# A mixture-of-experts kernel: row tiles gathered by GpSimd with a row address for every partition, in place of loads by SyncE from registers

## What was changed

The addresses `src` become one row number per partition and slot (block start plus partition number) instead of one block start per slot. The chain that makes them runs on 128 partitions instead of one. GpSimd gathers the 23 tiles with indirect transfers at the start of the expert phase, ahead of its four additions of `x` and `y`. SyncE loads no rows, and waits for the weight chunk before, ahead of issuing the next. With `SUB = 128`, `NQ` is 1, `FILLS` is 8 and `NSLOT` stays 23, so the new inner loops over `j` on TensorE run once. The dummy rows now all hold the token number 2048, and the scatter's spare addresses add the partition number from a constant instead; they come out the same.

```diff
+SUB = 128
+NQ = P // SUB
+NSLOT = -(-((2 * NB * S + NE * (SUB - 1)) // SUB) // NQ)
+FILLS = NB * S // SUB
...
-                nc.vector.tensor_scalar(g["src"], tile_row, float(P), None, ALU.mult)
+                nc.vector.tensor_scalar(g["src"], tile_row, float(SUB), con[:, C_ROW:C_ROW + 1], ALU.mult, ALU.add)
...
         @block.sync
         def _(sp):
-            first = [sp.value_load(g["src"][0:1, t:t + 1], min_val=0, max_val=(NXS - 1) * P) for t in range(2)]
-            sp.wait_ge(g["sent"][lay.n], NB * 2 * TS * 16)
-            for t in range(NSLOT):
-                r = first[t] if t < 2 else sp.value_load(g["src"][0:1, t:t + 1], min_val=0, max_val=(NXS - 1) * P)
-                sp.dma_start(acc[:, t, :], g["xs_dram"][lay.n][bass.ds(r, P), :]).then_inc(row_in[t], 16)
             if lay.n == 0:
                 fetch_keys(sp, 0)
                 fetch_keys(sp, 1)
             for c in range(1, C):
                 if c >= 2:
                     sp.wait_ge(dn_mm, (c - 1) * NSLOT)
+                sp.wait_ge(loaded, 16 * c)
                 sp.dma_start(ring[:, c % 2 * CHUNK_W:(c % 2 + 1) * CHUNK_W], g["wm_in"][lay.n][c]).then_inc(loaded, 16)
...
         @block.gpsimd
         def _(pool):
+            pool.wait_ge(g["sent"][lay.n], NB * 2 * TS * 16)
+            for t in range(NSLOT):
+                nc.gpsimd.indirect_dma_start(acc[:, t, :], None, g["xs_dram"][lay.n],
+                                             bass.IndirectOffsetOnAxis(ap=g["src"][:, t:t + 1], axis=0)).then_inc(row_in[t], 16)
             for q in range(NT // 2):
                 both = slice(2 * q, 2 * q + 2)
                 nc.gpsimd.tensor_tensor(x[:, both, :], x[:, both, :], y[:, both, :], ALU.add).then_inc(summed, 1)
...
-            "src": sb("src", [1, NSLOT], I32)[:],
+            "src": sb("src", [P, NSLOT], U32)[:],
```

More of the change, by code:

```diff
@@ L42 @@
 CF = 256
-NSLOT = (2 * NB * S + NE * (P - 1)) // P
+SUB = 128
+NQ = P // SUB
+NSLOT = -(-((2 * NB * S + NE * (SUB - 1)) // SUB) // NQ)
+FILLS = NB * S // SUB
 EW = KB * 2 * CF + CF // P * D
@@ L81 @@
 C_ID, C_TRI, C_ONE, C_MASK, C_COS, C_SIN = 0, 128, 256, 384, 640, 896
-C_GM, C_IOTA, C_THR, C_TILE, C_HALF, C_M1, C_M2, C_EROW, C_TOK, C_DUM, C_END = (
-    1152, 1156, 1164, 1172, 1196, 1212, 1213, 1214, 1222, 1238, 1239)
+C_GM, C_IOTA, C_THR, C_TILE, C_HALF, C_M1, C_M2, C_EROW, C_TOK, C_DUM, C_ROW, C_END = (
+    1152, 1156, 1164, 1196, 1220, 1236, 1237, 1238, 1246, 1270, 1271, 1272)
 W_N, W_G, W_GAM, W_END = 0, 8, 40, 41
@@ L105, in constants @@
     c[:, C_IOTA:C_IOTA + NE] = np.arange(NE)
-    c[:, C_THR:C_THR + NT] = P * np.arange(NT)
-    c[:, C_TILE:C_TILE + 24] = np.arange(24)
+    c[:, C_THR:C_THR + FILLS] = SUB * np.arange(FILLS)
+    c[:, C_TILE:C_TILE + NSLOT] = NQ * np.arange(NSLOT) + np.arange(P)[:, None] // SUB
     c[:, C_HALF:C_HALF + 2 * NT] = -0.5
     c[:, C_EROW:C_EROW + NE] = NB * S * np.arange(NE)
-    c[:, C_TOK:C_TOK + 2 * NT] = P * np.arange(2 * NT) + np.arange(P)[:, None]
-    c[:, C_DUM] = 2 * NB * S + np.arange(P)
+    c[:, C_TOK:C_TOK + 24] = P * np.arange(24) + np.arange(P)[:, None]
+    c[:, C_DUM] = 2 * NB * S
+    c[:, C_ROW] = np.arange(P) % SUB
     return c
@@ L379, in front_phase @@
     count = scratch(f"{tag}_count", [P, NE])
[L380 to L388, removed]
+    fills = scratch(f"{tag}_fills", [P, NE, FILLS])
+    tiles = scratch(f"{tag}_tiles", [P, NE])
+    end = scratch(f"{tag}_end", [P, NE])
+    passed = scratch(f"{tag}_passed", [P, NSLOT, NE])
+    skipped = scratch(f"{tag}_skipped", [P, NSLOT, NE])
+    expert = scratch(f"{tag}_expert", [P, NSLOT])
+    begun = scratch(f"{tag}_begun", [P, NSLOT])
+    tile_row = scratch(f"{tag}_tile_row", [P, NSLOT])
+    capped = scratch(f"{tag}_capped", [P, NSLOT])
     gap = scratch(f"{tag}_gap", [P, 3, NT])
@@ L1131, in then @@
                     dve.wait_ge(tail, n)
-                thr = con[0:1, C_THR:C_THR + NT].rearrange("p (o k) -> p o k", o=1).to_broadcast([1, NE, NT])
-                iota = con[0:1, C_TILE:C_TILE + NSLOT]
+                thr = con[:, C_THR:C_THR + FILLS].rearrange("p (o k) -> p o k", o=1).to_broadcast([P, NE, FILLS])
+                iota = con[:, C_TILE:C_TILE + NSLOT]
                 dve.wait_ge(count_mm, 1)
                 then(nc.vector.tensor_copy(count, psS[0][:, 0:NE]))
-                then(nc.vector.tensor_tensor(fills, count[0:1].rearrange("p (e o) -> p e o", o=1).to_broadcast([1, NE, NT]), thr, ALU.is_gt))
+                then(nc.vector.tensor_tensor(fills, count.rearrange("p (e o) -> p e o", o=1).to_broadcast([P, NE, FILLS]), thr, ALU.is_gt))
                 then(nc.vector.tensor_reduce(tiles, fills, AX_X, ALU.add))
[L1139 to L1142, removed]
+                then(nc.vector.tensor_tensor_scan(end, con[:, C_ONE:C_ONE + NE], tiles, 0.0, ALU.mult, ALU.add))
+                then(nc.vector.tensor_tensor(passed, end.rearrange("p (o e) -> p o e", o=1).to_broadcast([P, NSLOT, NE]),
+                                             iota.rearrange("p (t o) -> p t o", o=1).to_broadcast([P, NSLOT, NE]), ALU.is_le))
+                then(nc.vector.tensor_tensor(skipped, passed, tiles.rearrange("p (o e) -> p o e", o=1).to_broadcast([P, NSLOT, NE]),
                                              ALU.mult))
@@ L1146, in slots @@
                 then(nc.vector.tensor_tensor(begun, iota, begun, ALU.subtract))
-                then(nc.vector.scalar_tensor_tensor(out=tile_row, in0=expert, scalar=float(NB * S // P), in1=begun, op0=ALU.mult, op1=ALU.add))
-                nc.vector.tensor_scalar(g["src"], tile_row, float(P), None, ALU.mult)
+                then(nc.vector.scalar_tensor_tensor(out=tile_row, in0=expert, scalar=float(FILLS), in1=begun, op0=ALU.mult, op1=ALU.add))
+                nc.vector.tensor_scalar(g["src"], tile_row, float(SUB), con[:, C_ROW:C_ROW + 1], ALU.mult, ALU.add)
                 then(nc.vector.tensor_scalar(capped, expert, float(NE - 1), None, ALU.min))
@@ L1343, in hidden @@
                 c, t = divmod(s, NSLOT)
-                at[s] = nc.tensor.value_load(g["offs"][0:1, t:t + 1], min_val=0, max_val=(NE - 1) * EW)
+                at[s] = [nc.tensor.value_load(g["offs"][j * SUB:j * SUB + 1, t:t + 1], min_val=0, max_val=(NE - 1) * EW)
+                         for j in range(NQ)]
                 if t == 0:
@@ L1351, in hidden @@
                 for k in range(KB):
-                    w = at[s] + (c % 2 * CHUNK_W + k * 2 * CF)
-                    mm = nc.tensor.matmul(psH[s % 2][:], xsT[:, t, k, :], ring[:, bass.ds(w, 2 * CF)],
-                                          start=(k == 0), stop=(k == KB - 1))
+                    for j in range(NQ):
+                        w, rows = at[s][j] + (c % 2 * CHUNK_W + k * 2 * CF), slice(j * SUB, (j + 1) * SUB)
+                        mm = nc.tensor.matmul(psH[s % 2][rows, :], xsT[:, t, k, rows], ring[:, bass.ds(w, 2 * CF)],
+                                              start=(k == 0), stop=(k == KB - 1))
                 mm.then_inc(up_mm, 1)
@@ L1370, in down @@
                 for k in range(FB):
-                    w = at[s] + (c % 2 * CHUNK_W + KB * 2 * CF + k * D)
-                    mm = nc.tensor.matmul(psD[s % 2][:, 0:D], hidT[s % 2][:, k, :], ring[:, bass.ds(w, D)],
-                                          start=(k == 0), stop=(k == FB - 1))
+                    for j in range(NQ):
+                        w, rows = at[s][j] + (c % 2 * CHUNK_W + KB * 2 * CF + k * D), slice(j * SUB, (j + 1) * SUB)
+                        mm = nc.tensor.matmul(psD[s % 2][rows, 0:D], hidT[s % 2][:, k, rows], ring[:, bass.ds(w, D)],
+                                              start=(k == 0), stop=(k == FB - 1))
                 mm.then_inc(dn_mm, 1)
@@ L1444, in _ @@
                     ids = acc[:, :, D:XW].rearrange("p t o -> p (t o)")
-                    nc.vector.scalar_tensor_tensor(out=spare, in0=ids, scalar=float(2 * NB * S), in1=con[:, C_TILE:C_TILE + NSLOT],
+                    nc.vector.scalar_tensor_tensor(out=spare, in0=ids, scalar=float(2 * NB * S), in1=con[:, C_TOK:C_TOK + NSLOT],
                                                    op0=ALU.is_ge, op1=ALU.mult).then_inc(home_ok, 1)
                     dve.wait_ge(home_ok, 1)
-                    nc.vector.scalar_tensor_tensor(out=home, in0=spare, scalar=float(P), in1=ids,
+                    nc.vector.scalar_tensor_tensor(out=home, in0=spare, scalar=1.0, in1=ids,
                                                    op0=ALU.mult, op1=ALU.add).then_inc(home_ok, 1)
@@ L1805, in program @@
             "wgt": sb("wgt", [P, 3, NT]),
-            "offs": sb("offs", [1, NSLOT], I32)[:],
-            "src": sb("src", [1, NSLOT], I32)[:],
+            "offs": sb("offs", [P, NSLOT], I32)[:],
+            "src": sb("src", [P, NSLOT], U32)[:],
             "x_in": x_in, "ctx_t_in": ctx_t, "ctx_tok_in": ctx_tok, "ctx_rep_in": ctx_rep, "wqk_in": wqk,
```

## The program it belongs to

```python
t = h.reshape(-1, hd)                            # 1024 tokens, 256 wide
probs = softmax(t @ gate_w)
topw, topi = top_k(probs, 2)                     # two of eight experts
topw = topw / sum(topw)
combine = zeros((T, E)).at[arange(T)[:, None], topi].add(topw)
up = einsum('th,ehf->etf', t, w1)                # F = 512 in layer 0, 1024 in layer 1
gated = relu(up) * einsum('th,ehf->etf', t, w3)  # silu in layer 0
down = einsum('etf,efh->eth', gated, w2)
out = einsum('eth,te->th', down, combine)
```

## The kernel as it stood

| | before |
|---|---|
| time, median of 3 runs | 1280.38 us (1280.28 to 1284.96) |
| the profiled execution, time / span | 1280.61 us / 1278.8 us |
| mean granted TensorE clock | 0.934 of full speed |
| TensorE matmul busy | 1091.6 us (85%) |
| VectorE / ScalarE / GpSimd busy | 702.9 / 630.4 / 399.5 us |
| expert phases in the span | about 337 to 490 us, and 992 to 1279 us |

### Profiler output for the unedited kernel

The page is one execution under the profiler, slowest core; times in us unless marked ns, Lnnn a source line. Parts: engine busy times, 40 slices in busy tenths (PEclk is TensorE's granted clock), DMA queues, the critical chain, the costliest instruction groups (busy, mean ns, idle before and its releaser), DMA issues. The chain is left out here.

```text
span 1278.8 us, 22416 instructions
## 1 busy us (share of the span) xinstructions
PE 1091.6 (85%) x6440; PEld 757.4 (59%) x6440; DVE 702.9 (55%) x2492; ACT 630.4 (49%) x1801; POOL 399.5 (31%) x590
## 2 busy tenths in 40 slices
PE   3569999898399990699958999999995899999994
PEld 1558778797266550244436777777774566666652
DVE  5899988673224445788755647455553123332323
ACT  6235545454244330788866677676774342222221
POOL 4274555543200332332206344344353100000132
PEclk9989999999699995599979999999998899999997
DMA  9970000004271213511000000000014434040013
GB/s 326 296 198 2 1 18 1 18 25 191 63 310 52 104 66 106 203 63 49 25 0 2 1 2 19 2 2 18 2 36 196 145 149 198 1 193 5 17 46 131
DMA packets 44714, 104.89 MB, mean 82 GB/s; under 512 B 3456, under 2 KB 38080, under 8 KB 41920
## 3 DMA queue, kind: packets, MB, share of 16 engines
q1 hardware_dynamic: 40864, 93.33, 20.8%
q0 software_dynamic: 3744, 10.24, 2.3%
HBM read 67.03 MB, written 32.33 MB: 78 GB/s over the span
## 5 line engine op out<-in xcount | busy, mean ns | idle before, releaser
L1353 PE MATMUL bank<-ring,e_xsT 128*128 x552 | 263.4, 600 | 0.7 <-ACT e_xsT L1394 0.7
L696 ACT ACTIVATE a_p<-a_p,a_nmax 128x128 f32<-128x128 f32 (+1 forms) x384 | 170.1, 444 | 168.5 <-DVE a_nmax L1064 168.2
L845 POOL TENSOR_TENSOR a_p<-a_p,a_rinv 128x256 f32<-128x256 f32 x192 | 154.7, 826 | 242.7 <-DVE a_rinv L1072 242.5
L1427 DVE TENSOR_TENSOR e_hid<-e_up,bank 128x256 f32<-128x256 f32 x138 | 58.1, 421 | 238.1 <-ACT e_up L1401 179.9
L1401 ACT ACTIVATE e_up<-bank 128x256 f32<-128x256 f32 x138 | 52.9, 383 | 267.6 <-PE bank L1353 267.5
L1327 POOL DMA_INDIRECT ys<-rows,e_home x46 | 44.2, 960 | 361.5 <-DVE rows L1436 360.6
L1353 PEld LDWEIGHTS bank<-ring,e_xsT 128*128 128x128 f32 x552 | 105.1, 192 | 76.8 <-issue 70.1
L1064 DVE CUSTOM_DVE_ANT_0 a_p<-bank,con 128x128 f32<-128x128 f32 (+1 forms) x384 | 115.8, 353 | 47.9 <-issue 47.6
L1372 PE MATMUL bank<-ring,e_hidT 128*128 x552 | 141.8, 380 | 0.0
L535 PE MATMUL bank<-a_yb,whi_qkv 128*128 128x256 f32 x640 | 135.6, 308 | 7.1 <-DVE a_yb L1024 4.5
L535 PEld LDWEIGHTS bank<-a_yb,whi_qkv 128*128 128x128 f32 x640 | 103.8, 196 | 31.4 <-issue 23.3
(11 more groups left out here) (205 smaller groups left out, 1928.4 us busy)
## 6 DMA issues: line engine op xcount, KB each, us to landing
ring<-wm SPq DMA_DIRECT2D x6, 6144.0 KB, 18.2
xs<-g_zero SPq DMA_DIRECT2D x2, 9252.0 KB, 60.5
wraw<-wa SPq DMA_DIRECT2D x10, 1024.0 KB, 11.8
rows<-xs SPq DMA_DIRECT2D x46, 128.5 KB, 2.0
k_rep<-ctx_rep SPq DMA_DIRECT2D x4, 1024.0 KB, 5.3
ring<-ys SPq DMA_DIRECT2D x16, 256.0 KB, 5.4
x_xslot<-x_xq SPq DMA_DIRECT2D x16, 256.0 KB, 2.6
keys<-k_part SPq DMA_DIRECT2D x4, 512.0 KB, 2.6
```

The costliest lines, as they stand in the source:

```text
L696: nc.scalar.activation(p, p, ACT.Exp, scale=-1.0, bias=nmax[u % 3][:, k:k + 1], accum_out=total[u % 3][:, k:k + 1]).then_inc(expd, 1)
L845: nc.gpsimd.tensor_tensor(p, p, r[:, :, k:k + 1].to_broadcast([P, 2, n]), ALU.mult).then_inc(p_ok, 1)
L1353: mm = nc.tensor.matmul(psH[s % 2][:], xsT[:, t, k, :], ring[:, bass.ds(w, 2 * CF)], start=(k == 0), stop=(k == KB - 1))
L1427: nc.vector.tensor_tensor(hid[s % 2], up[s % 2], psH[s % 2][:, CF:2 * CF], ALU.mult).then_inc(hid_ok, 1)
```

## A guess before measuring

The prediction took TensorE to bound the kernel where the change acts; 1280 us plus 10 us in layer 1 and 1 us in layer 0 gave 1291 us, range 1278 to 1304 us.

## Measured

Slower: a run takes 2.1% more time than it did.

| | before | after |
|---|---|---|
| time, median | 1280.33 us | 1308.08 us (1307.43 to 1309.47) |
| ratio, 95% interval | | 1.021 (1.0194 to 1.0226): slower, clear of the noise, by about 2% |
| profiled execution's span | 1278.8 us | 1306.8 us |
| TensorE matmul busy | 1091.6 us | 1092.9 us |
| first result copied, layer 0 (start) | 351.3 us | 364.5 us |

TensorE does the same work. At the first mark the changed kernel is 13.2 us late, at the second 27.8 us, and its span is 28.0 us longer. GpSimd's last scatter ahead of layer 1's expert phase lies between the marks and is 14.7 us late. So the first tiles of layer 0 cost 13.2 us, the stretch from there to layer 1's expert phase 1.5 us, the first tiles of layer 1 another 13.1 us, and the rest of the program adds 0.2 us.

A forecast was written before the change was run, and what follows sets the result against it.

The forecast's parts named there:

- what bounds the stage: Expert phases: TensorE bounds, waiting once for the first row tile, then working without pause at about 3.05 us a step.
- GpSimd's pitch of 1.26 us: Gathers: 0.96 us per indirect transfer plus 0.3 us between them, well under the 3.05 us tile step.
- the first tile would land within 1 us of before: Start of expert phase: undisturbed, the first tile lands within 1 us of where it did; time stays at 1280 us.
- the additions and the addresses on 128 partitions: Four additions, together 4.92 us, are needed only at the end; the DVE address chain is as long as on one partition.
- the engines alternate between the queues: Gathers beside the 6 MB chunk: a gather needs about 3 x 2.3 = 7 us; only two or three land during it.
- The packet itself was taken as 2.3 us: The weight chunk takes 18.4 us in 144 packets: eight of 49 KB, about 2.3 us each, on each of 16 engines.
- The strongest way to the other side: Small packets slip past large ones, the first tile comes a microsecond sooner in each layer, and the kernel takes 1278.5 us.
- layer 0 counted as 1 us: Layer 0's expert phase: the chunk issued beside the first gathers was forecast to lose 1 us.
- two small loads go first and let several tiles through: Layer 0: two small loads precede the chunk and let several tiles through, so the loss was counted as 1 us.
- layer 1 counted as 10 us: Layer 1's expert phase: gathers held back beside the weight chunk were forecast to lose some 10 us.
- five tile steps before and one during the load: Layer 1: TensorE would have done about 15 / 3.05 = 5 tiles by then and does about one; some 10 us lost.

## Review

### Why the prediction was right on the cause and wrong on the size

**The main cause, outright.** The change moves a 6 MB weight load from behind the row tiles to beside the first of them. While both run, the DMA engines take one packet of the load for each packet of the gathers (95 against 89 in 11.4 us of layer 1), and the load's are 49 KB and take 1.8 us each, while the gathers' are 2.9 KB on average. So the first tiles come late and TensorE stands still. VectorE copies each tile's first result; the copy of layer 0's first tile began at 364.5 us in place of 351.3, that of layer 1's last tile at 1099.5 in place of 1071.7. Between the two, GpSimd's last scatter ahead of layer 1's expert phase began at 1002.8 us in place of 988.1, 14.7 us late. So the opening of layer 0's expert phase lost 13.2 us, that of layer 1's 27.8 - 14.7 = 13.1 us, and the attention phase between them 1.5 us, together 27.8 of the 28.0 us in the span. The changed kernel took 1308.08 us against 1280.33 us. With SyncE's key loads and weight load held back until the gathers had landed, and the gathers left with GpSimd, the ratio to the kernel before was 1.0002 (0.999 to 1.0013) in place of 1.021. With the rows loaded by SyncE as before, and only the large loads moved early on ScalarE's queue, it was 1.0253. With the change's gathers and the load as early as the change has it, but cut to 2 KB packets, it was 1.0072.

**What isn't explained: the 1.5 us between the phases.** They arise in 3.4 us of layer 1's attention phase, across which TensorE's lateness grew from 13.1 to 14.6 us and in which the granted clock was 0.50 of full speed, the 1.2 GHz level, and 1.00 in the kernel before; TensorE had stood idle for 2.2 us ahead of it in both. The other three kernels with gathers show the same stretch, the two with row loads by SyncE do not. With one trace of each, whether the change makes it stays open.

**Right: what bounds the stage.** The prediction said that TensorE waits once for the first tile and then never. That was so before (one wait, 12.2 us with the phase change in it, in layer 1). Any later tile that comes more slowly than one per tile step of 3.05 us is a loss, and tiles 2 and 3 of layer 0 were: each came 5.8 us behind the one before it.

**Right: the change's own operations cost next to nothing.** It said that GpSimd's pitch of 1.26 us is enough, that the first tile would land within 1 us of before, and that the additions and the addresses on 128 partitions don't matter. With the large loads held back until the gathers had landed, which leaves all the rest of the change in, the opening of layer 0 lost 1.3 us and that of layer 1 nothing, and the timed ratio, 0.999 to 1.0013, is too coarse to show even that. The 1.3 us go with the second tile: TensorE turns two tiles before its first step, and by GpSimd the second follows 1.3 us behind the first.

**Right: the mechanism.** It argued that the engines alternate between the queues, so that a gather of three packets an engine lets three packets of the chunk pass. In layer 1, 89 packets of the gathers went by beside 95 of the chunk, nearly one for one. The two tiles of layer 0 that came wholly under the chunk came 5.8 us apart, which is some three packets. The packet itself was taken as 2.3 us, from the 18.4 us of the whole transfer; by the engines' busy share before, 56.3% of 27 us for eight packets, it is 1.9 us, and 1.8 us by that share beside the gathers. The Trainium skill, in "DMA: Bandwidth & Descriptors", section "Queues, rings and completion order", says that each DMA engine goes round the queues that have work for it and switches only between packets. The trace and the runs agree: beside 49 KB packets the two gathers that landed in layer 1 took 11.2 and 15.7 us, beside 2 KB packets a gather took 5.9 us (median), with none 2.8 us. The strongest way to the other side, small packets slipping past, did not happen.

**Wrong: layer 0 counted as 1 us; it lost 13.2.** The step that failed was "two small loads go first and let several tiles through". Only two tiles got through.

- The two key loads (2.10 MB in 288 packets, so 8 KB each) let the first gather through only after 6.9 us, where it takes 2.8 undisturbed. With the keys beside the gathers and the chunk behind them, layer 0 lost 6.2 us, against 1.3 with both behind them: the keys cost 4.9 us.
- The chunk then cost 13.2 - 6.2 = 7.0 us, because it holds back every gather behind it, and two tiles are a stock of only two steps. In 1.5 of these 7.0 us TensorE worked and was slow: after a wait of 3.1 us the granted clock fell to 0.51, and the third tile step took 3.39 us in place of 1.88. The prediction had no term for that.
- The split between keys and chunk is good to about 1 us, as the first gather began 0.9 us later in the trace with the keys alone.

**Mis-sized: layer 1 counted as 10 us; its opening lost 13.1.** The forecast counted five tile steps before and one during the load; four steps of 3.05 us are 12.2 us, which it put at some 10. TensorE did no step during the load: the program turns tiles 0 and 1 ahead of the first step, and tile 1 landed 17.0 us after the first gather began (1024.0 - 1007.05), as the chunk ended. The first gather took 11.2 us and not 7. Three packets of 1.9 us and the 2.8 us that an undisturbed gather takes, which the forecast left out, are 8.5 us; the other 2.7 us are a later start, told below. With the large loads behind the gathers the opening of layer 1 lost nothing.

**The sum, corrected.** Chunk 7.0 + 13.1, keys 4.9, GpSimd's pitch 1.3, and 1.5 between the phases whose cause is open: 27.8 us, against 11 forecast and 28.0 in the span. The measured 1308.08 us lie above the range of 1278 to 1304 us. The direction, slower, had a chance of 0.60.

### What to carry to other kernels

When a load is moved off a queue that it shared with others, look at what stood behind it: in-order issue on one queue was the thing that kept a 6 MB prefetch away from 128 KB loads that TensorE was waiting for. Let a prefetch that has slack (here it landed at 1017.8 + 18.8 = 1036.6 us in the kernel before, ahead of a last first-chunk copy at 1071.7) wait on the semaphore of the short loads, as it did in one run here at no measured cost (ratio 1.0002), or cut it into short packets, which recovered two thirds. To size such a collision, take the time of one of the other queue's packets (the engines' busy time by packets, not the whole transfer's time) times the packets per engine of the short load, add the short load's own undisturbed time and, for the first one, the 2.5 to 3 us more that it took here, and then ask how many tiles TensorE has in stock; if the first step needs two tiles, the second one's landing is what counts.

### What the runs showed of the hardware that was not expected

- The first gather that meets a running load waits longer than three of its packets. Beside packets of 49 KB, 8 KB and 2 KB it took 11.2, 6.9 and 5.6 us, so 8.4, 4.1 and 2.8 us more than the 2.8 us alone. Three packets are 5.7 us (56.3% of 27 us for eight packets an engine, 1.9 us each), 1.1 us (23.7% of 24 us for 16 packets an engine, 0.36 us each) and 0.3 us (71.4% of 19 us for 161 an engine, under 0.1 us each). Some 2.5 to 3 us more are left in each case, whatever the packet's length. Beside the two longer packets they lie ahead of the gather's first packet: it started 4.7 us after GpSimd began the gather beside 49 KB packets and 4.5 us beside 8 KB ones, against 1.7 us alone. Beside 2 KB packets it started after 2.5 us, so there most of the rest comes later. What makes them stays open. It is part of why short packets did not bring all of the time back.
- A row load by SyncE suffers more than a gather by GpSimd. Under the chunk its first tile took 16.3 us against 11.2 us. The row loads moved 1426 packets for 11 tiles where the kernel before ran undisturbed (1.31 MB from 337 to 350 us), so about 130 a tile and under 1 KB each, while a gather has 48. That is eight an engine against three, and the chunk has eight. With the chunk early on ScalarE's queue 93 packets of the row loads went by beside 93 of the chunk from 1017.2 to 1027 us, and the first tile landed as the chunk ended.
- The Trainium skill, in "DMA: Bandwidth & Descriptors", section "Issuing engines are not separate DMA queues", says that transfers of all issuing engines run on the same 16 DMA engines and interleave. The runs agree: the load issued by ScalarE held back SyncE's row loads (ratio 1.0253) as SyncE's held back GpSimd's gathers (1.021).
